# Attention in an AdaLN mixture-of-experts block: one ACTIVATE over two score banks

### Which function is being tuned?

```python
q = _apply_rotary(qkv[:, :, 0], cos, sin)      # S = 2048, N_HEADS = 16, HEAD_DIM = 32
k = _apply_rotary(qkv[:, :, 1], cos, sin)
v = qkv[:, :, 2]
scale = 1.0 / np.sqrt(HEAD_DIM)
scores = jnp.einsum('bthd,bshd->bhts', q, k * scale)
causal_mask = jnp.triu(jnp.full((S, S), NEG_INF, dtype=scores.dtype), 1)
scores = scores + causal_mask
attn = jax.nn.softmax(scores, axis=-1)
out = jnp.einsum('bhts,bshd->bthd', attn, v)
...
x = x + ga * _L0_attn_ref(h, L0_attn_Wqkv_w, L0_attn_Wqkv_b)
```

### What does the change do?

The two ACTIVATEs of a key tile, one for each head, become one. It waits until the score matmuls of both heads are done, reads both banks of `s_bank` and writes two neighbouring buffers of `probs`; then it adds 2 to the semaphore that had got 1 from each. Buffers, the order of TensorE's work and its waits (`scores` waits for `s_exp` up to `blk - 1`) stay as they are.

```diff
@@ -632,13 +632,12 @@
                         if n < N_S:
                             c, kt = SLOTS[n]
                             q0 = first_query(c, kt + j)
-                            for h in range(2):
-                                blk = 4 * n + 2 * j + h
-                                act.wait_ge(s_s, st * N_BLK + blk + 1)
-                                if j == 0 and h == 0 and not (first and n < 2):
-                                    act.wait_ge(s_pv, st * N_S + n - 1)
-                                nc.scalar.activation(probs[:, blk % KEEP_P, q0:], s_bank[:, h, q0:], ACT.Exp,
-                                                     scale=DH ** -0.5).then_inc(s_exp, 1)
+                            blk = 4 * n + 2 * j
+                            act.wait_ge(s_s, st * N_BLK + blk + 2)
+                            if j == 0 and not (first and n < 2):
+                                act.wait_ge(s_pv, st * N_S + n - 1)
+                            nc.scalar.activation(probs[:, blk % KEEP_P:blk % KEEP_P + 2, q0:], s_bank[:, :, q0:], ACT.Exp,
+                                                 scale=DH ** -0.5).then_inc(s_exp, 2)
                         if j == 0:
                             if n >= 2 and ended_chunk(n - 2) is not None:
                                 copy_o(st, ended_chunk(n - 2), first)
```

### What did one profiled run look like?

The page is one execution under the profiler, slowest core; times in us unless marked ns, Lnnn a source line. Parts: engine busy times, 40 slices in busy tenths (PEclk is TensorE's granted clock), DMA queues, the critical chain, the costliest instruction groups (busy, mean ns, idle before and its releaser), DMA issues. The chain is left out here.

```text
span 1595.7 us, 23424 instructions
## 1 busy us (share of the span) xinstructions
PE 1415.8 (89%) x6865; PEld 859.7 (54%) x6865; DVE 944.5 (59%) x1498; ACT 675.5 (42%) x1216; POOL 515.6 (32%) x534
## 2 busy tenths in 40 slices
PE   8899938999999999999999463099999999999996
PEld 6444415334443433343433152078888888888885
DVE  2687736565655665556662365166676676766674
ACT  2222201455554555455555331154444554544543
POOL 1122220112121211121111447535555454554454
PEclk9999965999998999899999755589999999999998
DMA  9333275113223131313000450166667677677776
GB/s 304 125 106 106 79 204 113 28 37 71 62 46 81 28 75 33 81 28 80 2 1 1 101 219 27 28 171 167 164 162 202 184 184 168 168 177 200 173 191 152
DMA packets 106026, 180.63 MB, mean 113 GB/s; under 512 B 28418, under 2 KB 55554, under 8 KB 101442
## 3 DMA queue, kind: packets, MB, share of 16 engines
q1 hardware_dynamic: 85058, 136.39, 30.5%
q0 software_dynamic: 20896, 43.34, 13.1%
HBM read 131.32 MB, written 48.09 MB: 112 GB/s over the span
## 5 line engine op out<-in xcount | busy, mean ns | idle before, releaser
L661 DVE TENSOR_REDUCE max_part<-m_bank 128x2 f32<-128x1024 f32 (+2 forms) x320 | 325.9, 1061 | 254.3 <-PE m_bank L743 187.2
L640 ACT ACTIVATE probs<-s_bank 128x512 f32<-128x512 f32 (+3 forms) x640 | 309.1, 533 | 293.9 <-PE s_bank L770 289.0
L790 PE MATMUL o_bank<-probs,v_h 128*33 128x512 f32 (+3 forms) x1280 | 270.5, 545 | 0.0
L770 PE MATMUL s_bank<-q_st,k_st 98*128 98x512 f32 (+3 forms) x640 | 239.0, 437 | 16.8 <-ACT probs L640 6.3
L1408 POOL DMA_INDIRECT out<-y_sb,rows_i x96 | 172.3, 1795 | 190.9 <-DVE y_sb L1521 170.7
L770 PEld LDWEIGHTS s_bank<-q_st,k_st 98*128 98x128 f32 x640 | 107.2, 191 | 175.9 <-issue 92.5
L1591 PE MATMUL gu<-x_p,w_gu_p 128*128 128x320 f32 x1152 | 176.5, 311 | 2.8 <-DVE x_p L1491 2.8
L1591 PEld LDWEIGHTS gu<-x_p,w_gu_p 128*128 128x128 f32 x1152 | 173.8, 190 | 7.5 <-DVE x_p L1491 3.0
L599 POOL TENSOR_SCALAR_AFFINE_SELECT probs<-probs 128x256 f32<-128x256 f32 x128 | 52.1, 410 | 326.5 <-ACT probs L640 326.5
L1386 POOL DMA_INDIRECT x_g<-x_norm,rows_g x102 | 105.5, 1035 | 101.3 <-issue 54.3
L790 PEld LDWEIGHTS o_bank<-probs,v_h 128*33 128x33 f32 x1280 | 62.1, 111 | 119.7 <-issue 108.0
(11 more groups left out here) (179 smaller groups left out, 1874.1 us busy)
## 6 DMA issues: line engine op xcount, KB each, us to landing
w_gu<-in_w_gu SPq DMA_DIRECT2D x35, 768.0 KB, 5.1
q_st<-qk_parts SPq DMA_DIRECT2D x48, 256.0 KB, 8.2
k_st<-qk_parts SPq DMA_DIRECT2D x48, 256.0 KB, 8.8
w_d<-in_w_d SPq DMA_DIRECT2D x35, 256.0 KB, 6.4
w_d<-in_w_d SPq DMA_DIRECT2D x70, 128.0 KB, 7.1
c_gu<-in_w_gu_s SPq DMA_DIRECT2D x17, 512.0 KB
qk_parts<-part_hi SPq DMA_DIRECT2D x32, 256.0 KB, 2.5
qk_parts<-part_lo SPq DMA_DIRECT2D x32, 256.0 KB, 2.8
```

The costliest lines, as they stand in the source:

```text
L640: nc.scalar.activation(probs[:, blk % KEEP_P, q0:], s_bank[:, h, q0:], ACT.Exp, scale=DH ** -0.5).then_inc(s_exp, 1)
L661: nc.vector.tensor_reduce(max_part[:, :, i, c], m_bank[:, u % 2, :, 0:w], AX.X, ALU.max).then_inc(s_red, 1)
L770: nc.tensor.matmul(s_bank[:, h, q0:], k_st[s][h][:, (kt + j) * P:(kt + j + 1) * P], q_st[s][h][:, c * CH + q0:(c + 1) * CH], start=True, s ...
L790: last = nc.tensor.matmul(o_bank[64 * h:64 * h + DH + 1, c % 2, q0:], v_h[s][h][:, kt + j, :], probs[:, (4 * n + 2 * j + h) % KEEP_P, q0:] ...
```

### How long did it take before?

| what | value |
|---|---|
| time, median of 3 runs (lowest to highest) | 1598.17 us (1596.01 to 1604.13) |
| the profiled execution's own time | 1597.4 us |
| its span | 1595.7 us |
| mean granted clock of TensorE, whole span | 0.923 |
| busy in the span: TensorE, VectorE, ScalarE, GpSimd | 89%, 59%, 42%, 32% |
| attention, 400 to 500 us: TensorE, VectorE, ScalarE busy | 99.0, 60.5, 54.1 us |
| the same stretch: granted clock | 1.00 |
| last pair of heads, 800 to 880 us: TensorE, VectorE, ScalarE busy | 75.8, 31.6, 44.6 us |

### What was predicted before the run?

The prediction took TensorE to set the pace in the attention stage. Delays of 43 + 3 + 7, about 50 us with something off for slots waiting for VectorE, led to 1646 us, range 1620 to 1668.

### Faster or slower?

The kernel now needs 4.5% more time.

The kernel with the change takes 1671.99 us (median of 4 runs, 1664.34 to 1679.72) against 1601.01 us before (4 runs, 1596.01 to 1604.13): ratio 1.0451, 95% interval 1.041 to 1.0491. It is slower by about 71 us. The forecast of 1646 us had the direction; the time lies above its range of 1620 to 1668.

What follows compares the result with a forecast made beforehand.

Steps and rivals of the forecast that it cites:

- Step 1: Attention stage: TensorE busy nearly throughout, ScalarE about half of a 4 to 4.5 us slot; a shorter ACTIVATE alone gains nothing.
- Step 2: Two-bank exponential on ScalarE: 0.84 ns a column plus 167 ns fixed, 1.03 us for 1024 columns against 1.08 for two.
- The rival by which it would take about 0.65 us: Two-bank ACTIVATE far cheaper a column, done before the second of two; about 1598 us; chance within 0.5% 0.07.
- Step 3: Second tile's score matmuls: ACTIVATE starts about 0.22 us later, both matmuls wait behind it, pair ends 0.38 us later.
- Step 4: Transposes and product with V behind those scores need nothing from them but queue behind; the 0.38 us is paid in full.
- Step 5: Chunk-ending slots, with short exponentials, mostly hide the delay: 0.1 us in 28; something off for slots waiting for VectorE.
- The forecast's terms in a pair: Attention slots before the last 20: 0.38 us in 112 and 0.1 us in 28, giving 43 + 3 us.
- The last pair of heads: The last 20 slots, where no maximum matmuls stand between: 0.35 us each, 7 us.

### Why the direction was right and the size was not

The change merges two exponentials of one PSUM bank each into one over both banks. The kernel became 4.5% slower, 1671.99 us against 1601.01. The main cause is the coarser hand-over of the two score banks between TensorE and ScalarE, not the merged instruction: with two separate ACTIVATEs that only start together and release together the kernel took 1676.55 us, as slow as the merged form. Starting together alone cost 1.7%, releasing together alone 1.6%. A slot below is the work on two key tiles for both heads of a pair, 20 slots a pair of heads, numbered from 0; both of its tiles use the same two banks. The forecast's steps in turn:

- Step 1, that TensorE sets the pace and a shorter ACTIVATE is worth nothing by itself: right. ScalarE's exponentials fell from 309.1 to 286.8 us of busy time and the kernel gained nothing. The Trainium skill, page "Perfetto Trace Analysis", section "Optimizing Scalar/DVE Operations", says that grouping into larger operations can improve throughput "if the engine is saturated", and puts ScalarE's overhead for an access to PSUM at about 51 ns. The trace comes near: merging saved 64 ns (twice 199.1 us over 366, or 1088 ns, to 1024 ns), on an engine that was busy for 42% of the span.
- Step 2, the length of the two-bank ACTIVATE, 1.03 us worked out from the 128- and 512-column forms: right, 1024 ns. The rival by which it would take about 0.65 us and the kernel stay near 1598 us is out.
- Step 3, the delay in a usual slot, 0.38 us: too small, 0.46 was measured. The price of waiting for one more score matmul was right: with two ACTIVATEs that only start together, the exponentials began 0.23 us later, where the forecast had 0.22. But the merged ACTIVATE began another 0.05 us later (0.28 in all), which uses up the 0.06 us by which it is shorter than the two; the forecast had counted the shorter length as a gain. Another 0.02 us or so lies between its end and the next weights. (The forecast's times add up to 722.18, the end at 721.45 and 0.73 us; its 722.21 holds 0.03 us that it does not name, less than the 0.05 us from the end of the exponentials to the waiting weights in the slot before, 721.28 to 721.33.)
- Step 4, that what follows the second tile's scores needs nothing from the exponentials, so that the delay is paid once: failed. A slot has a second hand-over, from the second tile to the next slot, hidden only behind a long product with V. In two slots of each pair of heads, 6 and 12, that product takes 0.85 us instead of 1.91, TensorE waits at both ends, and the slot grows by 0.93 us: 2 x 0.55 us x 8 pairs is 9 us above the forecast's 0.38. The first slot of a pair, with the same short product, grows by 0.66 us, 2 us more in all. In slots 6 and 12 starting together alone adds 0.23 and releasing together alone 0.47 us, less than 0.93 in sum.
- Step 5, that slots which end a chunk mostly hide the delay and that something comes off for waits on VectorE: right. Slots 5, 11 and 19 grew by 0.10 to 0.21 us. In front of slot 10 TensorE waits for VectorE (0.65 us before, 0.24 after), and slot 9 grew by 0.01 us; slot 1 became 0.30 us shorter, as a wait of 0.29 us for VectorE in it went away. Over eight pairs these two are 6 us below the forecast's terms, and the forecast had taken off about 5.
- Not in the forecast: stretches of lower clock. In the profiled execution three slots in the middle of a pair of heads are 1.5 to 1.7 us too long, which none is in the profile before. One has its product with V at 3.59 us instead of 1.91 and a granted clock of 0.72 in this stretch, a mixture of the two levels of 2.4 and 1.2 GHz:

```profile
core 0: us, PE busy (x) PEld busy (x) DVE busy (x) ACT busy (x) POOL busy (x), PEclk, DMA share, GB/s
755.00:762.78 7.78, 6.96 (x41) 2.81 (x37) 4.10 (x5) 3.03 (x4) 1.06 (x3) 1.00 0.00 1
762.78:768.94 6.16, 5.79 (x18) 1.58 (x18) 2.94 (x6) 2.54 (x3) 0.00 (x0) 0.72 0.00 0
```

TensorE had been idle for 0.37 to 0.43 us three times in the 5 us before the product, waiting for exponentials. Over the six middle pairs, what slots have above their medians sums to 17.7 us after and 13.0 before, so this is about 5 of the 71 us. With both couplings and two ACTIVATEs it is 23.0, with the joint start alone 10.5, with the joint release alone 11.2; the mean granted clock of the attention stage is 0.98 before, 0.97 after, 0.95 with both couplings and two ACTIVATEs, and 0.98 with either alone. This is most of why the two couplings alone cost some 27 and 26 us and both together 75: median slots give 3.9 and 3.7 us a pair of heads alone and 8.2 together, which is only about 5 us over eight pairs. Whether the waits bring the clock down was not isolated. The changed kernel with two of its products with V moved forward (last paragraph of this part) waits less than it does without the move (33.8 us for exponentials in front of score matmuls against 77.3) and has more of such slots, at a mean clock of 0.96, so the total of the waits does not decide it.

Together: 64.5 us from median slots, about 5 from the clock, of 70.7 in the stage. The forecast's terms in a pair, 16 slots at 0.38 and 4 at 0.1 us, make 52 us over eight pairs. To reach 64.5, the twelve usual slots (2 to 4, 7, 8, 10 and 13 to 18) add 6.5 us, slots 6 and 12 8.8 and slot 0 2.2; slot 9 and the slots that end a chunk take back 3.0 and 1.9. The last pair of heads, which has no maximum matmuls in between, grew by 8.3 us where the forecast had 7. So the terms that were too small are the delay of a usual slot, 0.46 us and not 0.38, and the second hand-over, which stood at nothing.

Moving the two heads' products of one key tile in front of the second tile's scores, with the merged ACTIVATE left in place, brought the kernel to 1641.58 us, which bears out that much of the loss is TensorE waiting at that point of its queue.

### What carries over to other kernels?

Before merging two instructions that each free a buffer, look at who waits for the first one: one semaphore for both makes the consumer start after the last producer and gives both buffers back after the last read, and either half cost 1.6 to 1.7% here while the merge saved 64 ns on an engine that limited nothing. Price it at every place where the buffers change hands, with the shortest work that ever stands in between, not the usual one. The page "Perfetto Trace Analysis" of the Trainium skill, section "Matmuls", asks to rotate independent matmul groups through different PSUM banks so that the evacuation of one overlaps the next group's matmuls. The trace agrees: with both banks read by one instruction, the exponentials of one head no longer overlap the next score matmul of the other, and the idle time before the score matmuls rose from 16.8 to 84.7 us.

### What did the runs show of the hardware?

- An exponential of fp32 from PSUM takes 598 ns for 512 columns and 1024 ns for 1024, about 0.83 ns a column and 172 ns fixed. The Trainium skill, page "ScalarE: Activation LUTs", section "Rules for kernel authors", gives about 0.83 ns an element, which agrees, and a fixed part of about 0.3 us for a form with the bias as a pointer, which this kernel does not use; its trace has 0.17 us. Two in a row take 1.08 us, so only part of the fixed time can be saved by merging.
- Two matmuls with 33 weight columns, on output partitions from 0 and from 64, run side by side: the product of one head took 1.05 us alone (two instructions, 512 columns), and both heads' took the same 1.05 us (four instructions). First the timeline of the changed kernel with one product moved:

```profile
661.15 1.05 PE L792 MATMUL o_bank<-probs,v_h 128*33 128x512 f32 x2
```

And that of the kernel with the pair moved:

```profile
757.88 1.05 PE L792 MATMUL o_bank<-probs,v_h 128*33 128x512 f32 x4
```

Taking one product out of its pair raised their busy time from 277 to 418 us and the kernel from 1672 to 1721 us. The Trainium skill, page "TensorEngine Tiling (Array Packing)", section "When to Use Tiling", names column tiling for at most 64 columns on the left side, twofold; the trace agrees. So in this kernel the matmuls that run side by side have to stay neighbours in the program.
